# Narrower value products, earlier key blocks and a later pass over x in a four-layer gated transformer kernel

### Which function is being tuned?

```python
x = x + jnp.tanh(g_xattn[0]) * _L0_xattn_ref(_layernorm(x), ctx, ctx, mask, ...)   # 16 heads of 8
x = x + jnp.tanh(g_ffn[0]) * _L0_ffn_ref(_layernorm(x), ...)                       # 8 experts, top 2
x = x + jnp.tanh(g_xattn[1]) * _L1_xattn_ref(_layernorm(x), ctx, ctx, mask, ...)
x = x + jnp.tanh(g_ffn[1]) * _L1_ffn_ref(_layernorm(x), ...)                       # attention over x + 8 experts
x = x + jnp.tanh(g_xattn[2]) * _L2_xattn_ref(_layernorm(x), ctx, ctx, ...)
x = x + jnp.tanh(g_ffn[2]) * _L2_ffn_ref(_layernorm(x), ...)                       # 16 experts, top 32 tokens each
x = x + jnp.tanh(g_xattn[3]) * _L3_xattn_ref(_layernorm(x), ctx)
x = x + jnp.tanh(g_ffn[3]) * _L3_ffn_ref(_layernorm(x), ...)   # inner: t = x*rsqrt(mean(x*x)+eps)*norm_scale; x + moe(t)
# every attention of 16 heads:
V = value @ w_v + b_v                       # (b, 64, 16 heads x 8)
scores = jnp.einsum('bhqd,bhkd->bhqk', Q, K) / math.sqrt(8)
ctx = jnp.einsum('bhqk,bhkd->bhqd', softmax(scores), V)
```

### What does the change do?

Three things change. A value product takes as its moving operand only the 64 columns of the heads whose parity its partitions hold, so a group fills half a bank, read without gaps. Key and query blocks get separate semaphores, and in the second attention the first three key blocks are built before POOL waits for the queries. In the last turn of the last layer's experts, POOL makes the weight split first and `normed_x_added` after it.

```diff
         def value_source(b, p2):
-            return bank[b][p2 * S:(p2 + 1) * S, :].rearrange("p (n i j c) -> p n i j c", i=2, j=2, c=DK)[:, :, p2, :, :]
+            return bank[b][p2 * S:(p2 + 1) * S, 0:HALF // 2].rearrange("p (n j c) -> p n j c", j=2, c=DK)
...
                     for i in range(4):
                         b = 4 * g + i
-                        for rows in (slice(0, S), slice(S, P)):
-                            last = mm(bank[banks[n % 2]][rows, i * P:(i + 1) * P], src[:, b * S:(b + 1) * S], w)
+                        for p2 in range(2):
+                            heads = w.rearrange("p (n i c) -> p n i c", i=2, c=2 * DK)[:, :, p2, :]
+                            last = mm(bank[banks[n % 2]][p2 * S:(p2 + 1) * S, i * S:(i + 1) * S], src[:, b * S:(b + 1) * S], heads)
...
-                    pe.wait_ge(blocks_ready, 2 * g + 2)
+                    pe.wait_ge(keys_ready, g + 1)
+                    pe.wait_ge(blocks_ready, g + 1)
...
+                def key_block(m, t, g):
+
+                    n = g % 3
+                    after(pool, shifted_psum, 4 * (g - 2))
+                    k_src = sources(m)[1]
+                    cols = slice(t * P, (t + 1) * P)
+                    pool.tensor_tensor(k_blk[:, n, :, :].rearrange("p b (i k) -> p b i k", i=QUAD),
+                                       k_src[:, cols].rearrange("p (b k) -> p b k", b=2).unsqueeze(2)
+                                       .broadcast_to([P, 2, QUAD, S]),
+                                       const[:, C_PM:C_PM + QUAD].unsqueeze(1).unsqueeze(3).broadcast_to([P, 2, QUAD, S]),
+                                       ALU.mult).then_inc(keys_ready, 1)
+
                 def blocks(m, t, g):
...
-                    after(pool, shifted_psum, 4 * (g - 2))
-                    q_src, k_src = ((qT, kT[:, 0, :]), (qT, kT[:, 1, :]), (qT, kT[:, 0, :]), (xT, ctxT))[m]
+                    if m != 1 or t > 2:
+                        key_block(m, t, g)
+                    q_src = sources(m)[0]
...
-                pool.wait_ge(proj_ready, (2, 9, 12)[calls[0]])
                 if calls[0] == 1:
                     pool.wait_ge(k1_ready, 2)
+                    for t in range(3):
+                        key_block(1, t, NT + t)
+                pool.wait_ge(proj_ready, (2, 9, 12)[calls[0]])
                 pipeline(calls, tile_step, while_draining)
...
                     def body(e, first, last):
+                        plain(e, first, last)
                         if last:
                             normed_x_added()
-                        plain(e, first, last)
```

More of the change, by code:

```diff
@@ L379, in build @@
         xT_psum, xT_ready = sem("xT_psum"), sem("xT_ready")
-        blocks_ready, scores_done, max_ready = (sem(n) for n in ("blocks_ready", "scores_done", "max_ready"))
+        blocks_ready, scores_done, max_ready = (sem(n) for n in ("query_blocks_ready", "scores_done", "max_ready"))
+        keys_ready = sem("key_blocks_ready")
         raw_ready, high_ready, signs_ready = sem("raw_max_ready"), sem("max_high_ready"), sem("signs_ready")
@@ L1630, in mha, with sources @@
             def mha(*calls, while_draining=None):
+                def sources(m):
+                    return ((qT, kT[:, 0, :]), (qT, kT[:, 1, :]), (qT, kT[:, 0, :]), (xT, ctxT))[m]
+                def key_block(m, t, g):
[8 more added lines that the diff above has]
+                                       ALU.mult).then_inc(keys_ready, 1)
                 def blocks(m, t, g):
```

### Where does the old version spend its time?

How to read it: one execution, slowest core, us unless ns; L and a number is a source line. 1 busy time by engine, 2 the same in 40 slices (tenths; PEclk the granted TensorE clock), 3 DMA queues, 4 the chain that set the end, 5 groups by cost and what they waited for, 6 DMA issues and landing times.

```text
span 507.0 us, 14556 instructions
## 1 busy us (share of the span) xinstructions
PE 468.1 (92%) x5993; PEld 350.5 (69%) x6009; DVE 327.3 (65%) x753; ACT 229.3 (45%) x528; POOL 163.8 (32%) x263
## 2 busy tenths in 40 slices
PE   8999799998998999999868899999997897999976
PEld 3677567884775445777636787778776456889866
DVE  5887366664672697888735855455441675787855
ACT  1526753203466201567774424444433456556530
POOL 4446511305563301788630112222110310211920
PEclk9999999999999999999999999999999999999989
DMA  8990005440000000000000212112202201033111
GB/s 281 322 166 5 22 1 159 148 122 2 3 4 1 1 1 1 3 5 3 25 21 1 83 40 68 47 50 57 63 24 74 54 1 44 23 135 125 64 43 52
DMA packets 29186, 29.71 MB, mean 59 GB/s; under 512 B 2224, under 2 KB 25280, under 8 KB 29120
## 3 DMA queue, kind: packets, MB, share of 16 engines
q1 hardware_dynamic: 27952, 27.18, 18.7%
q10 hardware_dynamic: 1168, 1.60, 1.1%
HBM read 28.17 MB, written 0.59 MB: 57 GB/s over the span
## 4 chain that ended last, share of the span: by engine, by line
PE 71%; DVE 8%; POOL 7%; issue 7%; ACT 5%; DMA 2%; POOLq 0%; SPq 0%; ACTq 0%; DVEq 0%
PE psum L614 67%; DVE x_tok L2192 2%; POOL w_up_lo L1692 1%; DMA wT<-in_projections 1%; POOL rstd_slot L1678 1%; POOL x_tok L1724 1%; PE psum L749 1%; DVE stats L1825 1%; PE psum L1086 1%; DVE x_norm L1835 1%; PE psum L623 1%; POOL shift_slot L1680 1%; POOL x_tok L1663 1%; DVE x_tok L2030 1%; DMA w_dn<-in_L_ffn_down_proj 0%
## 5 line engine op out<-in xcount | busy, mean ns | idle before, releaser
L1692 POOL TENSOR_TENSOR w_up_lo<-w_up,w_up_hi 128x512 fp32r<-128x512 f32 (+1 forms) x32 | 38.7, 1209 | 202.2 <-ACT w_up_hi L1380 126.5
L614 PEld LDWEIGHTS psum<-w_dn,hid 128*32 128x32 f32 (+1 forms) x1344 | 80.3, 138 | 12.4 <-issue 7.2
L614 PE MATMUL psum<-w_dn,hid 128*32 128x128 f32 (+1 forms) x1344 | 85.5, 276 | 3.2 <-issue 1.9
L614 PE MATMUL psum<-xT_hi,w_up_lo 128*128 128x512 f32 x136 | 60.4, 444 | 7.6 <-POOL w_up_lo L1692 3.2
L1847 DVE TENSOR_REDUCE raw_max<-psum 128x8 f32<-128x512 f32 x64 | 41.2, 686 | 23.1 <-PE psum L614 23.0
L614 PE MATMUL psum<-xT_hi,w_up_hi 128*128 128x512 f32 x136 | 54.0, 397 | 0.0
L614 PE MATMUL psum<-xT_lo,w_up_hi 128*128 128x512 f32 x136 | 54.0, 397 | 0.0
L1357 ACT ACTIVATE probsT<-psum 128x1024 f32<-128x1024 f32 x32 | 32.8, 1024 | 42.8 <-PE psum L614 42.8
L1641 POOL TENSOR_TENSOR k_blk<-kT,const 128x512 f32<-128x512 f32 x24 | 24.9, 1039 | 57.4 <-PE psum L614 43.4
L2102 DVE TENSOR_TENSOR hid<-act_out,psum 128x512 f32<-128x512 f32 x28 | 19.2, 687 | 37.3 <-ACT act_out L1516 37.3
L614 PE MATMUL psum<-zero_bf 128*128 128x512 bf16 x157 | 41.6, 395 | 1.8 <-POOL zero_bf L1600 0.9
(11 more groups left out here) (233 smaller groups left out, 957.6 us busy)
## 6 DMA issues: line engine op xcount, KB each, us to landing
comb_row<-combine SPq DMA_DIRECT2D x15, 512.0 KB, 4.1
v_blk<-in_value_zeros SPq DMA_DIRECT2D x2, 2048.0 KB, 18.0
w_up<-in_L_ffn_w SPq DMA_DIRECT2D x32, 128.0 KB, 2.4
w_dn<-in_L_ffn_w SPq DMA_DIRECT2D x16, 128.0 KB, 2.2
w_up<-in_L_ffn_mlp_w SPq DMA_DIRECT2D x8, 256.0 KB, 2.8
hid<-in_ctx SPq DMA_DIRECT2D x2, 512.0 KB, 15.8
w_up<-in_L_ffn_gate_up_proj SPq DMA_DIRECT2D x8, 128.0 KB, 2.4
w_dn<-in_L_ffn_mlp_w SPq DMA_DIRECT2D x8, 128.0 KB, 2.8
```

The costliest lines, as they stand in the source:

```text
L614: return nc.tensor.matmul(o, l, r, start=start, stop=stop)
L1692: pool.tensor_tensor(w_up_lo[:, slot, 0:m], w_up[:, slot, 0:m], w_up_hi[:, slot, 0:m].bitcast(F32), ALU.subtract).then_inc(w_lo_ready[f], 1)
```

### What were the times without the change?

| what | value |
| --- | --- |
| median of three runs | 509.29 us (508.5 to 509.58) |
| profiled execution: time, span | 508.82 us, 507.0 us |
| PE, DVE, ACT, POOL busy | 92%, 65%, 45%, 32% of the span |
| PE share of the chain that ended last | 71% (DVE 8%, POOL 7%) |
| opening values (64 instructions on PE) | 13.42 to 17.13 us |
| first experts' values (2 x 32 instructions) | around 69.8 and at 81.53 us |
| second half of x normalised for the second attention | from 116.66 us on DVE |
| second layer's last values | from 176.55 us |
| POOL's `normed_x_added` | 471.2 to 483.4 us |
| the last low part of weights on POOL | 483.37 to 485.06 us |
| first and second half of the final sums on DVE | 501.83 and 503.62 us |

### What did the forecast say?

Bound by TensorE waiting for POOL's last weight split, streaming the second layer's products, and waiting for rows VectorE normalises before the second attention. 4.4 + 0.8 + 1.2 - 1.9 = 4.5 us saved, so 504.8 us, range 502.7 to 507.2.

### Faster or slower?

Run time went down by 0.81%.

| what | before | changed |
| --- | --- | --- |
| median of 20 runs each | 510.1 us (508.06 to 515.16) | 505.68 us (503.81 to 510.19) |
| ratio, 95% interval | | 0.9919 (0.9895 to 0.9944) |
| profiled execution: time, span, mean granted clock | 508.82, 507.0 us, 0.993 | 509.69, 507.9 us, 0.983 |

The profiled execution of the changed kernel happens to be one in which TensorE's clock fell often: among its 20 runs the spans go from 502.0 us at a mean granted clock of 0.997 to 508.4 us at 0.980. So its whole span says little, and its stages are read one by one, each beside its own clock.

What follows compares the result with a forecast made beforehand.

Steps and rivals of the forecast that it cites:

- The split first: Last expert: POOL's weight split before its pass over x returns 2.76 us wait plus up to 1.7 us clock, about 4.4.
- The cut columns: Value products: 64 instead of 128 columns take about 0.9 us off each group of 32; 0.8 plus 1.2 us counted.
- its places: Where value products gain: opening 0, first experts 0.8 us (one of two groups), second layer 1.2 of 1.9 us.
- The early key blocks: Second attention: normalisations beside POOL's block building lose 1.9 us before the queries; gain at most 0.21 us before first scores.
- slower case: Products gain nothing, idle before queries halves TensorE's clock (1.9 + 1.7 us lost), POOL's pass cancels the split: 512.9 us, chance 0.03.

### Why was the prediction right in sum, and which step was too small?

The forecast was 504.8 us, 4.5 us below the kernel before; measured were 505.68 against 510.1 us, ratio 0.9919 (0.9895 to 0.9944), 4.1 us. (Microseconds saved are the ratio to the kernel before times its median, so they differ somewhat from the difference of two medians.) The main cause of the saving is the order of GpSimd's last weight split and its pass over x: with that order alone changed, the kernel took 506.35 against 510.89 us, ratio 0.9908, 4.7 us less (2.7 to 6.7).

**The split first: 4.4 us forecast, 4.7 us in the run, 4.62 us in the traces. Right.** In the page before, GpSimd looks harmless at 32% busy. But the last low half of weights stood behind 12 us of its other work, and the first product that needs it waited 2.76 us. This wait of TensorE was paid twice: the 5 us behind it ran at a granted clock of 0.66. The distance from the last high half of weights to the last activation fell from 17.18 to 12.56 us: 3.00 us because that product comes sooner (forecast 2.76), 1.62 because the clock stays up behind it (forecast up to 1.7). The pass over x moved to where nothing waits for it and ended 4.8 us ahead of its reader.

**The cut columns: 2.0 us forecast, 3.0 us in the run (1.2 to 4.7), 2.0 us in the traces. Right, with its places.** A group of 32 instructions fell from 1.97 to 1.15 us, 0.82 us (forecast 0.9). The forecast gave no working for the 0.9: its two figures, 1.97 us for 32 instructions and 0.69 us for 16 of 64 columns, give only 1.97 - 2 x 0.69 = 0.59 us taken as they are, because each group's time has a fixed part that doubling counts twice. The opening's group of 64 instructions, 3.71 us long, shows that part: one more instruction costs (3.71 - 1.97) / 32 = 0.0544 us, which leaves 0.23 us fixed. With it one of 64 columns costs (0.69 - 0.23) / 16 = 0.029 us and a group of 32 takes 1.15 us, as measured. In the first experts 0.8 us was gained on the path, which is one of the two groups; in the second layer 1.2 us of about 1.6, because VectorE's sums then follow its copies without a gap and set the pace. The opening gained nothing, as its first tiles wait for VectorE: with the columns alone cut, the chain that ended last was 0.25 us ahead of the one before where TensorE takes up the first normalised tiles (18.31 against 18.56 us), owing to an earlier start, and only 0.09 us ahead at 79.85.

**The early key blocks: a loss of 1.9 us forecast, 3.3 us in the run with them alone (1.4 to 5.2), 3.1 and 4.7 us in two traces. The sign was right, the term too small in both traces.** The mechanism came from the opening of the kernel before, where four normalisations took 3.20 us beside GpSimd's block building; in the second attention they took 1.11 us alone. With the change they took 3.30 us. With a single wait added, so that GpSimd builds the three blocks behind the normalisations, they took 1.12 us again and the whole kernel 504.51 against 510.89 us, ratio 0.9859, 7.2 us less (5.1 to 9.3) instead of 4.1 (2.9 to 5.4). In SBUF — State Buffer, section "Who interferes with whom", the Trainium skill says that VectorE's `tensor_scalar` in its faster two-port modes and GpSimd's instructions take a shared pair of ports in turn, whole instructions at a time, and the one that comes second is blocked. The trace agrees with that rule: the normalisations, which began 0.07 us after the blocks, take about 1.06 us each, as long as one block, and only the last takes 0.34 us, as all do alone; it ends 0.34 us after the last block. The three blocks last 3.03 us, no longer than the 3.04 they take behind the normalisations, so all of the cost falls on VectorE. That the normalisations run in such a mode no row shows.

The step that failed is the clock. The forecast priced the fall of TensorE's clock behind the longer wait only in its slower case, at 1.7 us, and left it out of the sum, where a share of it belonged. In the changed kernel's trace TensorE idles 2.9 us and then runs at a granted clock of 0.50, 1.2 GHz, from 120 to 125 us. Of 4.73 us that the first scores come later after the start of the normalisations, 1.91 are VectorE's delay, as forecast, and 2.82 the clock. This was shown by eleven warm-up products put in the wait: the normalisations still took 3.30 us, the clock stayed at 1.00, and the first scores came 7.17 us after the first normalisation instead of 9.99 (5.26 before the change). In the trace with the early key blocks alone the wait was 2.89 us and the first scores came after 8.35 us, so the clock cost 1.18 us there. TensorE: Matmul & The Clock Gate, "Part 1: The HAM clock gate" in the Trainium skill, describes it as a gate that passes half the pulses unless the engine has been busy; the trace agrees with its two levels, 0.50 and 1.00.

What the key blocks were meant to bring hardly exists: in the kernel before, six warm-up products already stood ahead of the first scores, and blocks built in time, behind the normalisations, make them 0.15 us earlier (5.11 instead of 5.26 us). Without early blocks, the other two parts took 504.83 against 510.38 us, ratio 0.9877, 6.3 us less (3.7 to 8.8).

The parts taken singly have ratios of 0.9908, 0.9942 and 1.0064; their product is 0.9914, the whole change 0.9919. The change's parts thus add within the intervals, and by the medians one of them takes back over a third of what the others bring.

How large the clock's share is on average is not settled: with and without the warm-up products the intervals of the run times overlap. It differs between executions. In the profiled one the stretch from 115 to 125 us had granted clocks of 0.83 and 0.50, which is 5 x 0.17 + 5 x 0.50 = 3.35 us of full clock lost; the two fastest of the changed kernel's 20 runs, at a mean of 0.997 over 502 us, lost about 1.5 us in all, so the fall of that size was not in them. An estimate of the average from these numbers: the split gives 4.6 us and the columns 2.0 us in the traces, the whole change 4.1 us in the run times, so the early blocks cost about 2.5 us and the clock about 0.6 of them, give or take the 1.3 us of the interval. So it is partly luck that the sum came out this near: with the 2.82 us of the profiled execution in every run it would have been 507.6 us, outside the range of 502.7 to 507.2.

### What carries over to other kernels?

Look in an engine's program order for long work that nobody needs soon standing ahead of a short operation that TensorE waits for; swapping the two was worth the wait and the slow clock behind it here (3.00 and 1.62 us). Before work is moved into idle time of GpSimd, see what VectorE does there: if that is, on the path, a `tensor_scalar` as here or an operation with two SBUF inputs, start GpSimd behind it. Price a new TensorE wait of two to three microseconds with the clock too, as a range (here 1.2 to 2.8 us for one and the same wait), and read from the trace whether such a wait elsewhere in the kernel cost it.

### What did the runs show of the hardware?

- The spread between executions of one kernel goes with the granted clock: the changed kernel's 20 spans run from 502.0 us at 0.997 to 508.4 us at 0.980. In the traces the clock fell at different places: at the start of the third attention (195 to 205 us) three of the eight profiled kernels show 0.66 or 0.68 over 5 us and the other five 1.00, although none of the edits touches that stretch.
- An idle gap of TensorE of 2.9 us cost 2.82 us in lost clock in one trace, as much as itself, and 1.18 us in another; a gap of 2.76 us in the last experts cost 1.62 us behind it. In the last experts the clock fell only after TensorE had resumed (1.00 until 486.0 us, products again from 485.11), in the second attention while it still idled (0.63 from 118 to 119 us, products again from 119.06).
- VectorE's operation with two SBUF inputs is slowed beside GpSimd as well: `hid<-act_out,lin` took 1.77 us where GpSimd's split of 1.61 us ran, and 0.69 us without it. There TensorE did not wait for it.

```profile
484.54 1.77 DVE L2003 SCALAR_TENSOR_TENSOR hid<-act_out,lin 128x512 f32<-128x512 f32 x1
...
487.17 0.69 DVE L2003 SCALAR_TENSOR_TENSOR hid<-act_out,lin 128x512 f32<-128x512 f32 x1
```
